# Centred weights in place of normalised rows, and the low halves on GpSimd, in a graph and expert kernel

**Trace summary.** The page is one execution under the profiler, slowest core; times in us unless marked ns, Lnnn a source line. Parts: engine busy times, 40 slices in busy tenths (PEclk is TensorE's granted clock), DMA queues, the critical chain, the costliest instruction groups (busy, mean ns, idle before and its releaser), DMA issues.

```text
span 1735.9 us, 35435 instructions
## 1 busy us (share of the span) xinstructions
PE 1204.1 (69%) x9631; PEld 794.3 (46%) x9632; DVE 1194.8 (69%) x1998; ACT 956.5 (55%) x1975; POOL 618.4 (36%) x626
## 2 busy tenths in 40 slices
PE   3077079999999999999998900006999999990000
PEld 2055045555555555555555900005777777770000
DVE  8999977777777777777763394414777777772666
ACT  6567946666666666666666203314677777770111
POOL 2000075444444444444400707770111111115773
PEclk8589579999999999999997555557999999995555
DMA  8912521111111111111100448743433434436575
GB/s 245 310 61 86 161 81 39 37 37 37 37 37 37 37 38 37 37 37 37 37 15 7 157 146 277 235 139 104 118 121 121 118 118 118 120 112 193 177 218 156
DMA packets 133258, 183.77 MB, mean 106 GB/s; under 512 B 15458, under 2 KB 110335, under 8 KB 133108
## 3 DMA queue, kind: packets, MB, share of 16 engines
q1 hardware_dynamic: 94682, 108.62, 19.9%
q0 software_dynamic: 20928, 58.72, 10.1%
q10 hardware_dynamic: 17602, 15.87, 4.0%
HBM read 114.07 MB, written 69.07 MB: 106 GB/s over the span
## 4 chain that ended last, share of the span: by engine, by line
PE 58%; DVE 18%; POOL 9%; issue 6%; DMA 4%; ACT 3%; ACTq 1%; DVEq 0%; SPq 0%; POOLq 0%; PEldq 0%
PE ps L1233 32%; PE ps L1223 8%; PE ps L1326 7%; PE ps L1314 6%; POOL slots_d L367 6%; DVE keys L639 4%; DVE keys L638 4%; POOL listed L385 2%; PE ps L1270 2%; ACT arena L1125 2%; PE ps L1263 1%; POOL keys L385 1%; PE ps L1303 1%; DMA listed<-eo_d,small 1%; DMA keys<-eo_d,small 1%
## 5 line engine op out<-in xcount | busy, mean ns | idle before, releaser
L1233 PE MATMUL ps<-arena 128*128 128x512 f16 x2548 | 654.7, 380 | 0.0
L1072 ACT ACTIVATE arena<-ps 128x512 f16<-128x512 f32 x637 | 378.8, 596 | 235.0 <-PE ps L1223 233.0
L715 DVE TENSOR_TENSOR arena<-kp,arena 128x1664 f16<-128x1664 f16 x196 | 224.9, 1148 | 121.9 <-PE ps L1223 65.6
L1233 PEld LDWEIGHTS ps<-arena 128*128 128x128 f16 x2548 | 222.8, 98 | 151.6 <-issue 1.3
L1223 PEld LDWEIGHTS ps<-arena 128*128 128x128 f16 x2548 | 196.0, 98 | 146.1 <-DVE arena L715 4.1
L1223 PE MATMUL ps<-arena 128*128 128x128 f16 x2548 | 246.8, 220 | 3.8 <-DVE arena L715 3.8
L1125 ACT ACTIVATE arena<-ps,arena,back 128x128 f32<-128x128 f32 x452 | 180.3, 449 | 109.2 <-PE ps L1314 93.1
L715 DVE TENSOR_TENSOR arena<-listed,arena 128x1664 f16<-128x1664 f16 x196 | 232.3, 1185 | 0.0
L1314 PE MATMUL ps<-arena 128*128 128x128 f16 x2712 | 186.4, 222 | 0.3 <-DVE arena L889 0.2
L373 POOL DMA_DIRECT2D eo_d<-arena x113 | 61.2, 542 | 335.8 <-DVE arena L906 316.5
L1314 PEld LDWEIGHTS ps<-arena 128*128 x2712 | 171.9, 98 | 11.2 <-issue 1.2
(11 more groups left out here) (233 smaller groups left out, 1658.5 us busy)
## 6 DMA issues: line engine op xcount, KB each, us to landing
keys<-in_L_ffn_w_dram SPq DMA_DIRECT2D x64, 512.0 KB, 3.8
slots_d<-listed POOLq DMA_DIRECT2D x1, 14464.0 KB, 51.9
arena<-in_L_ffn_b_dram ACTq DMA_DIRECT2D x113, 128.0 KB, 3.1
arena<-slots_d SPq DMA_DIRECT2D x113, 128.0 KB, 3.3
eo_d<-arena POOLq DMA_DIRECT2D x113, 128.0 KB, 2.0
arena<-y_d SPq DMA_DIRECT2D x101, 128.0 KB, 2.4
y_d<-arena SPq DMA_DIRECT2D x49, 128.0 KB, 1.8
yn_d<-arena SPq DMA_DIRECT2D x1, 6272.0 KB, 20.0
```

The costliest lines, as they stand in the source:

```text
L715: last = V.tensor_tensor(hot[:, part, :].rearrange("p g (v w) -> p g v w", w=4), values.rearrange("p (g v w) -> p g v w", g=1, w=4).to_bro ...
L1072: A.activation(aT[:, g, :], ps[:, (u * NG + g) % 3, :], ACT.Copy).then_inc(s_at, 1)
L1233: last = T.matmul(ps[:, 3 + u, :], aT[:, g, j * 128:(j + 1) * 128], yk[:, g * 4 + j, :], start=g == j == 0, stop=g == NG - 1 and j == 3)
```

**Old kernel.**

- median of three executions: 1737.58 us (1736.98 to 1742.46)
- profiled execution: 1738.05 us, span 1735.9 us
- PE busy: 1204.1 us (69%)
- DVE busy: 1194.8 us (69%)
- ACT busy: 956.5 us (55%)
- POOL busy: 618.4 us (36%)

**Reference program.**

```python
# x: (6250, 256); src, dst: 200000 edges, sorted by dst; W1: (256, 512); W2: (512, 256)
x = x + gnn(layernorm(x), src, dst)       # agg = segment_sum(xn[edge_col], edge_row); ((agg + xn) @ W1 + b1) @ W2 + b2
x = x + ffn(layernorm(x))                 # 16 experts, top 2, w1 (16, 256, 512), w2 (16, 512, 256), layernorm behind
```

**Patch.** The columns of W1 W2 have their mean taken off (`centred`: TensorE sums the columns with a matrix of ones, VectorE subtracts), so that the raw x can be turned and multiplied: (x - mean) @ W is x @ (W - column means). The factor 1/std of each row is put on by ScalarE where the product leaves PSUM, which it now does twice: in fp32 to `yf`, in fp16 to the high half. GpSimd subtracts the two for the low half. The moments move behind the sort's runs of 8, factors and scales behind those of 16; of the 49 counts, 14 instead of 24 stand ahead of the tiles of y.

```diff
@@ -72,7 +72,7 @@
         wsq = area[:, 3072:3584].rearrange("p (a n) -> p a n", a=FH)
         wf0 = area[:, 3584:4096].rearrange("p (a n) -> p a n", a=FH)
         wf = area[:, 4096:4608].rearrange("p (a n) -> p a n", a=FH)
-        xs = area[:, 4608:5376].rearrange("p (u n) -> p u n", u=3)
+        yf = area[:, 4608:5376].rearrange("p (u n) -> p u n", u=3)
         xnT = area[:, 5376:5888].rearrange("p (u n) -> p u n", u=2)
         yb = area[:, 5888:6656].bitcast(fp16).rearrange("p (u n) -> p u n", u=3)
 
...
@@ -320,6 +321,11 @@
             pool.dma_start(slots_d.rearrange("(j p) f -> p j f", p=128),
                            zeros.rearrange("p (a f) -> p a f", a=1).to_broadcast([128, NCH, F])).then_inc(s_zero, 16)
 
+            for t in range(NT):
+                pool.wait_ge(s_yf, t + 1)
+                pool.wait_ge(s_hi, t + 1)
+                P.tensor_tensor(yb[:, t % 3, F:2 * F], yf[:, t % 3, :], yb[:, t % 3, 0:F], ALU.subtract).then_inc(s_lo, 1)
+
             pool.wait_ge(s_sorted, 1)
             pool.dma_start(keys_d.rearrange("(p c) -> p c", c=W), keys[0][0:R, :]).then_inc(s_keys, 16)
             pool.wait_ge(s_rounds, 1)
@@ -607,6 +613,12 @@
                 link(V.reciprocal(rstd[:, :], var[:, :]))
                 V.tensor_tensor(shift[:, :], mean[:, :], rstd[:, :], ALU.mult).then_inc(stat_sem, 1)
 
+            def centred():
+
+                dve.wait_ge(s_cm, 1)
+                V.scalar_tensor_tensor(wf0[:, :, :], ps[:, 1, 0:F].rearrange("p (a n) -> p a n", a=1).to_broadcast([128, FH, F]),
+                                       -1.0 / F, wf0[:, :, :], ALU.mult, ALU.add).then_inc(s_wc, 1)
+
             def x_stats():
 
                 dve.wait_ge(s_x, 96)
@@ -656,26 +668,16 @@
                         after(V.tensor_tensor(b[:, h, :, 1, :], a[:, h, :, 0, :], a[:, h, :, 1, :], ALU.max))
                 held[0] = 1 - held[0]
 
-            done_low = [0]
-
-            def low_halves(count):
-
-                for t in range(done_low[0], min(done_low[0] + count, NT)):
-                    dve.wait_ge(s_hi, t + 1)
-                    V.tensor_tensor(yb[:, t % 3, F:2 * F], ps[:, 2 + t % 3, 0:F], yb[:, t % 3, 0:F], ALU.subtract).then_inc(s_lo, 1)
-                    done_low[0] += 1
-
             sz = 2
             while sz < W:
                 k = sz // 2
                 while k:
                     halves_step(k, sz, k == sz // 2)
-                    if sz > 128 or sz == 128 and k < 32:
-                        low_halves(2)
                     k //= 2
-                if sz == 32:
+                if sz == 8:
+                    centred()
                     x_stats()
-                elif sz == 64:
+                elif sz == 16:
                     factors(s_ln, s_var, s_std)
                     scales()
                 sz *= 2
@@ -1002,13 +1004,15 @@
             for h in range(2):
                 last = A.activation(w1T[:, 2 * h:2 * h + 2, :].rearrange("p a n -> p (a n)"), ps[:, 5 + h, :], ACT.Copy)
             last.then_inc(s_w1Te, 1)
-            for S in range(4, 8):
+            for S in range(4, 6):
                 count(S)
             act.wait_ge(s_wf, 1)
             A.activation(wf0[:, :, :].rearrange("p a n -> p (a n)"), ps[:, 7, :], ACT.Copy).then_inc(s_wfe, 1)
-            act.wait_ge(s_wfe, 1)
+            for S in range(6, 8):
+                count(S)
+            act.wait_ge(s_wc, 1)
             A.activation(wsq[:, :, :].rearrange("p a n -> p (a n)"), wf0[:, :, :].rearrange("p a n -> p (a n)"), ACT.Square).then_inc(s_wfe, 1)
-            for S in range(8, 24):
+            for S in range(8, 14):
                 count(S)
             act.wait_ge(s_bnd, 1)
             A.activation(bound[:, 1:2], bound[:, 0:1], ACT.Sqrt).then_inc(s_bsq, 1)
@@ -1020,31 +1024,27 @@
             A.activation(biasb, ps[:, 0, 0:F], ACT.Copy, scale=scale[:, 0:1]).then_inc(s_wfs, 1)
             act.wait_ge(s_ln, NT + 1)
 
-            def normalise(t):
-                if t >= 3:
-                    act.wait_ge(s_T, t - 2)
-                A.activation(xs[:, t % 3, :], x_sb[:, t, :], ACT.Identity, bias=shift[:, t:t + 1], scale=rstd[:, t:t + 1]).then_inc(s_xs, 1)
-
             def turned(t):
                 act.wait_ge(s_T, t + 1)
                 if t >= 2:
                     act.wait_ge(s_Y, t - 1)
                 A.activation(xnT[:, t % 2, :], ps[:, t % 2, 0:F], ACT.Copy).then_inc(s_Te, 1)
 
-            def high_half(t):
+            def product_out(t):
                 act.wait_ge(s_Y, t + 1)
                 if t >= 3:
+                    act.wait_ge(s_lo, t - 2)
+                A.activation(yf[:, t % 3, :], ps[:, 2 + t % 3, 0:F], ACT.Copy, scale=rstd[:, t:t + 1]).then_inc(s_yf, 1)
+                if t >= 3:
                     act.wait_ge(s_yst[t % 3], 16 * (t // 3))
-                A.activation(yb[:, t % 3, 0:F], ps[:, 2 + t % 3, 0:F], ACT.Copy).then_inc(s_hi, 1)
-
-            for i in range(NT + 2):
+                A.activation(yb[:, t % 3, 0:F], ps[:, 2 + t % 3, 0:F], ACT.Copy, scale=rstd[:, t:t + 1]).then_inc(s_hi, 1)
+
+            for i in range(NT + 1):
                 if i < NT:
-                    normalise(i)
-                if 0 <= i - 1 < NT:
-                    turned(i - 1)
-                if 0 <= i - 2 < NT:
-                    high_half(i - 2)
-            for S in range(24, NT):
+                    turned(i)
+                if i:
+                    product_out(i - 1)
+            for S in range(14, NT):
                 count(S)
 
             act.wait_ge(s_rounds, 1)
@@ -1168,23 +1168,26 @@
                     last = T.matmul(ps[:, 7, f * F:(f + 1) * F], w1T[:, a, f * 128:(f + 1) * 128], w2s[:, a, :],
                                     start=a == 0, stop=a == HID // 128 - 1)
             last.then_inc(s_wf, 1)
+            pe.wait_ge(s_wfe, 1)
+            for f in range(FH):
+                last = T.matmul(ps[:, 1, 0:F], onesq[:, :], wf0[:, f, :], start=f == 0, stop=f == FH - 1)
+            last.then_inc(s_cm, 1)
             pe.wait_ge(s_wfe, 2)
             for f in range(FH):
                 last = T.matmul(ps[:, 1, 0:F], onesq[:, :], wsq[:, f, :], start=f == 0, stop=f == FH - 1)
             last.then_inc(s_sqT, 1)
 
             def turn(t):
-                pe.wait_ge(s_xs, t + 1)
                 if t >= 2:
                     pe.wait_ge(s_Te, t - 1)
                 for a in range(FH):
-                    last = T.transpose(ps[:, t % 2, a * 128:(a + 1) * 128], xs[:, t % 3, a * 128:(a + 1) * 128], ident[:, :])
+                    last = T.transpose(ps[:, t % 2, a * 128:(a + 1) * 128], x_sb[:, t, a * 128:(a + 1) * 128], ident[:, :])
                 last.then_inc(s_T, 1)
 
             def product(t):
                 pe.wait_ge(s_Te, t + 1)
                 if t >= 3:
-                    pe.wait_ge(s_lo, t - 2)
+                    pe.wait_ge(s_hi, t - 2)
                 for a in range(FH):
                     last = T.matmul(ps[:, 2 + t % 3, 0:F], xnT[:, t % 2, a * 128:(a + 1) * 128], wf[:, a, :],
                                     start=a == 0, stop=a == FH - 1)
@@ -1192,6 +1195,7 @@
 
             pe.wait_ge(s_firstE, 2)
             pe.wait_ge(s_wfs, 2)
+            pe.wait_ge(s_x, 96)
             for i in range(NT + 1):
                 if i < NT:
                     turn(i)
```

More of the change, by code:

```diff
@@ L225, in prog @@
         s_ln, s_var, s_std = sem("s_ln"), sem("s_var"), sem("s_std")
-        s_xs, s_T, s_Te, s_Y, s_hi, s_lo = (sem(n) for n in ("s_xs", "s_T", "s_Te", "s_Y", "s_hi", "s_lo"))
+        s_T, s_Te, s_Y, s_yf, s_hi, s_lo = (sem(n) for n in ("s_T", "s_Te", "s_Y", "s_yf", "s_hi", "s_lo"))
+        s_cm, s_wc = sem("s_cm"), sem("s_wc")
         s_yst = [sem(f"s_yst{u}") for u in range(3)]
```

**Estimate beforehand.** The end of VectorE's sort was taken to bound preparation, with later stages untouched: 28 us of collisions + 0.6 centring - 16.4 low halves = 12 us later, giving 1749 us, range 1736 to 1757.

**After the run.** Run time went up by 0.53%.

The changed kernel takes 1750.09 us (median of nine, 1746.47 to 1751.37) against 1739.31 us for the kernel before in the same runs: a ratio of 1.0053, 95% interval 1.0042 to 1.0064, so about 9 us slower by the ratio, while the two medians lie 10.8 us apart. 1749 us was forecast. The profiled execution has a span of 1748.4 us.

A forecast was written before the change was run, and what follows sets the result against it.

The forecast's parts named there:

- Which wait ends last: End of preparation: VectorE's sort, ending at 217.33 us, sets it; the change is the shift of this point, 12 us later.
- the 16.4 us that VectorE was spared: VectorE's sort: 49 low halves removed, 0.335 us each, 16.4 us less.
- The size of a collision: Sort beside GpSimd's low halves: each GpSimd operation costs VectorE 0.5 to 0.65 us, 49 x 0.57 = 28 us.
- Centring for 0.6 us: VectorE: one added centring pass of 512 columns, about 0.6 us.
- The moments: VectorE: the moments only change places, with no time added or removed for them.
- ScalarE's last count: ScalarE's end of preparation: 217.5 + 18.8 - 29 = 207 us, which doesn't matter beside the later sort.
- its work on the tiles would be 3 us shorter: ScalarE's pipeline of tiles: a little quicker without the normalising pass, 3 us.
- The way to the other side: Sort without GpSimd collisions ends at 202 us, ScalarE's counts at 207 set the end, about 1728 us; faster had chance 0.18.

The follow-up runs named there:

- the third placement: Changed kernel with low halves back on VectorE behind the runs of 64, ten of 24 early counts behind ScalarE's square root: 1743.87 us, ratio 1.0013.

**Why the prediction was right.**

The forecast of 1749 us was met by 1750.09 us, and it came about in the way that was forecast, with one term too large and one side path judged too short. That the two times agree to 1.1 us is partly luck: the forecast added 12 us to 1737.58, the median of three; the sort came 8.6 us later, and the kernel before had a median of 1739.31 in the nine runs of the comparison.

- Which wait ends last. The forecast took the whole effect as the shift of the end of VectorE's sort. That held: the sort ended 8.62 us later, the stages behind it passed the shift on, and the kernel is about 9 us slower (ratio 1.0053). When the end of the sort (217.33 us in the kernel before) was moved by other means, the time followed: with the low halves back on VectorE and no idle time, 219.34 us and a ratio of 1.0013; with GpSimd copying one tile in place of subtracting two, 212.15 us and 0.9958; with GpSimd only filling in zeros, 203.06 us and 0.9895.
- The main cause: the low halves, now on GpSimd, read SBUF while VectorE's gapless sort reads two inputs from SBUF, and each of the 49 holds up one sort instruction, 0.47 us each, 23.2 us in all, more than the 16.4 us that VectorE was spared. With GpSimd filling with zeros for as long but reading nothing, no sort instruction was held up, the sort ended at 203.06 instead of 225.95 us and the kernel took 1725.3 us. With 49 useless GpSimd additions put into the kernel before, it took 1755.61 us against 1742.37 in the same runs; 25 of them held up a sort instruction, and 24 found their turn beside VectorE instructions that read one input from PSUM, and cost nothing.
- The Trainium skill names such a collision, on the page "SBUF — State Buffer", section "SBUF: two separate sides": VectorE and GpSimd share a pair of SBUF ports, which one of them holds for a whole instruction, and a VectorE instruction with two SBUF inputs contends for it only with a GpSimd instruction that reads SBUF. What it says of reading agrees with the runs: 1.15 us for a sort instruction beside a subtraction, 0.70 beside the fill. That the pair is held for the whole instruction they don't show outright, as a subtraction of 0.67 us cost 0.47.
- The size of a collision was the term that was mis-sized. It was read from the start of the graph sums, where VectorE's instruction of 1.02 us took 1.54 and 1.67 beside GpSimd, so 0.57 us each and 28 us in all. In the sort it was 0.47 us and 23.2 us. Hence a sort 12 us later was forecast, and 8.6 came. The two readings belong to two kinds of GpSimd instruction. By their times, the 1.67 us stand beside an addition of fp16 inputs, the row below, and the 1.54 us beside an addition of fp32 inputs, which cost 0.52 us and lies nearer to what was measured.

```profile
232.13 0.68 POOL L341 TENSOR_TENSOR small<-arena 128x256 f32<-128x256 f16 x1
```

- Centring for 0.6 us: right; the one pass took 0.68 us at a distance of 0.60. The moments cost VectorE nothing by being earlier: with the low halves back on VectorE and every idle time taken out, the sort's end at 219.34 us was accounted for to 0.2 us without them, and the ratio was 1.0013 (0.9998 to 1.0027).
- ScalarE's last count was forecast at 207 us and ended at 215.76. The step that failed is that its work on the tiles would be 3 us shorter: it ran from 67.31 to 149.78 us, 82.5 us instead of 77.7 in the kernel before. Two long waits are in it, in which a GpSimd subtraction got no turn beside the sort and ScalarE waited for it (8.7 us in all). With GpSimd filling with zeros in place of subtracting, these waits were gone and the same work took 70.8 us. The waits for stores of y are not what made it longer: 8.9 us, against 20.3 in the kernel before. The late count didn't matter for the time, as was said, since 215.76 us still lies ahead of 225.95.
- The way to the other side was a sort without collisions, ending at 202 us, counts at 207 that set the end, and a time of 1728 us. With GpSimd's reads taken away it was 203.06, 204.3 and 1725.3 us. The end of the sort was right. The counts didn't set the end: the keys' store began at 203.51 us, behind the sort, while the last count still ran, and the ratio of 0.9895 (0.9870 to 0.9921) is a larger gain than the 10 us that were forecast for this way. The question was whether fp32 min and max collide as fp16 comparisons do; they do.

**What to carry to other kernels.**

Before moving elementwise work from VectorE to an idle GpSimd, look at what VectorE does at that time: beside a gapless stream of instructions with two SBUF inputs, a GpSimd instruction that reads SBUF costs VectorE half or more of its own time (0.47 of 0.67 us for a subtraction, 0.20 of 0.40 for a copy), and if VectorE did the work faster itself (0.34 us) the move loses. Where VectorE's stream has instructions with only one input in SBUF, GpSimd's can run beside these for nothing, as 24 of the 49 additions in the kernel before did. And when one part of a change is undone to test it, check that its new place hasn't made waits of its own: here ratios of 1.0048 and 1.0044 came from 7.0 and 5.2 us of idle VectorE that the tested kernel doesn't have, and only the third placement could be read.

**What wasn't expected of the hardware.**

GpSimd can be held up far longer than one VectorE instruction. The timeline of the changed kernel, its first subtraction and the sort beside it:

```profile
72.79 7.05 POOL L327 TENSOR_TENSOR arena<-arena 128x256 f16<-128x256 f32 x1 [33.54 <-ACT arena L1040]
...
78.63 0.69 DVE L651 TENSOR_TENSOR keys<-keys 104x512 f32<-104x512 f32 x1
79.35 1.04 DVE L650 TENSOR_TENSOR keys<-keys 104x512 f32<-104x512 f32 x1
80.31 1.15 DVE L651 TENSOR_TENSOR keys<-keys 104x512 f32<-104x512 f32 x1
```

For 6.5 us ten sort instructions in a row ran at full pace ahead of a subtraction that needs 0.67 us. Its turn came at 79.35 us, where VectorE paused for 0.12 us between two sizes of runs (the distance is 0.72 instead of 0.60 us), and from there VectorE was the one that waited. The next long wait, begun at 87.39 us, ended in the same way at the pause before 95.22. The fill of zeros, which reads nothing, didn't wait at all at that place:

```profile
72.90 0.53 POOL L329 MEMSET small<- 128x512 f32 x1 [33.57 <-ACT arena L1043]
```

The Trainium skill's page "SBUF — State Buffer", section "Who interferes with whom", has issue order decide who blocks; here GpSimd's instruction stayed behind ten that came after it, and the measurement decides. Why later subtractions mostly got their turn within one instruction is open.
